# A routing chain split over three engines: tables on ScalarE, the block plan on GpSimd, another layout of the token rows

## The chip, the cores and the metric

The kernel runs on one core of one Trainium2 chip. The metric is the device time of one execution in microseconds (us); the figure given is the median of several executions. Five engines matter here: TensorE (PE, with its weight loads PEld), VectorE (DVE), ScalarE (ACT), GpSimd (POOL) and SyncE (SP, which only issues DMAs and waits).

## What is computed

3,125 nodes with 256 features go through one graph layer and then one mixture-of-experts layer.

```
xn = layernorm(x)
agg = segment_sum(xn[dst], src)              # 53,125 edges
h = relu(relu(relu((agg + w*xn) W1^T) W2^T) W3^T)
x = x + h + xn
u = layernorm(layernorm(x)) * gamma + beta   # what the experts read
logits = u Wr + br;  two largest of 8 experts, weights = softmax of the two
x = x + ffn, where
ffn = sum over the two experts e of weight_e * (gelu(u W1[e] + b1[e]) W2[e] + b2[e])
```

The rest of the text is about the step between the logits and the first expert matmul, the routing.

## The kernel before, in words

Tokens lie on T = 125 partitions by NT = 25 tiles. First come the edges (one-hot products on PE), then the small layers by five groups of five tiles, the logits, the routing, and the expert loop. The result without the expert part is written to `out` first, and the expert loop adds to it by scatter.

**Routing.** Every token makes two pairs (token, expert), k = 0 and 1. The pairs of an expert are ranked, and each expert gets whole blocks of P = 128 rows, so the last block of an expert has padding rows. There are room for NB = 56 blocks and always a multiple of four is run; with these inputs the counts per expert are 1104, 737, 999, 554, 979, 531, 618 and 728 (worked out from the reference), which are 9, 6, 8, 5, 8, 5, 5 and 6 blocks: 52, all of them used. DVE does nearly all of it in one chain of small instructions, where `done` counts an instruction on a semaphore and `settle()` waits for all counted so far:

- PE gives counts in PSUM (lines 882 and 883); DVE scans them to `tot`, rounds up to whole blocks (`floor_of`, three settled instructions, lines 955 to 959), and gets a position for every pair (`pos`), its block (`pblk`) and its place in it (`plane16`).
- For each k it makes one-hot tables over the 128 places (`oh_lane`, 3,200 wide) and the 56 blocks (`oh_blk`, 1,400 wide), and two tables of values (`oh_val`: tile number and pair number, 1,400 wide each). `pair_oh` releases 25 matmuls of PE per k (line 889), which sum into PSUM which token sits at each place of each block.
- DVE then works out per block the expert (`ebt`, `ebf`, `ebi`), the number of quads of blocks (`quads_i`), and from the PSUM result the rows to gather (`moves[..., 0]`, semaphore `slots_ready`) and, later, the rows to scatter to (`moves[..., 1]`, `sidx_ready`), `which` (the two weights' mask) and `landed`.
- A padding row gathers the one zero row behind the token rows in DRAM (row N) and must add its zero to a row that nothing else is adding to: it takes the row of the same place one block back; in the first block of an expert a token that the expert doesn't own (`spare_lane`, `oh_spare`, `spare_val`, 16 matmuls at line 932).

**Queues behind it.** `slots_ready` is waited for by POOL (which issues the gathers of expert rows as indirect DMAs, line 489), by ACT (which copies an expert's first weights, line 669) and by PE. Then each block b is: PE turns the gathered rows (line 903, after DVE's `copy_x` at line 1373 they are `xgT`), PE multiplies (line 914), DVE adds b1 (1395), ACT takes gelu (680), PE multiplies (925), DVE adds b2 and weights (1404, 1408), POOL scatters with add (497). PE's own order has the turn of block b + 1 ahead of the matmuls of block b.

**Who lets a scatter go.** SP runs `let_scatter`: block b may be scattered when the scatter of b - 2 has landed and, where `landed[b]` asks for it, that of b - 1 as well (line 420). Before, it asks for it in the first and the last block of each expert and in unused blocks:

```
landed_f[0] = max(first_col[b], first_col[b+1])     # strict: first or last block of an expert
landed_f[1] = max(landed_f[0], unused)
landed = max(16 * landed_f[1] + quads_before, 16)
```

The functions that the diff touches:

## Time and profile before

| What | Value |
|---|---|
| Median of 3 executions | 458.65 us (455.27 to 459.91) |
| The profiled execution | 461.05 us |
| Its span, first to last instruction | 458.8 us |
| Mean granted TensorE clock | 0.908 |
| PE busy | 385.8 us (84%) |
| DVE busy | 308.5 us (67%) |
| ACT busy | 222.9 us (49%) |
| POOL busy | 151.3 us (33%) |

The profile is of one execution; 2.25 us of its time lie outside the span. Busy shares are means over stages with different limits: the stage between 221 and 248 us, which the change edits, is 6% of the span. Times in the rows are microseconds from the start of the span.

### The profile page before, as it was taken

How to read it: one execution, taken by the hardware profiler on the slowest of the kernel's cores; microseconds unless marked ns; L12 is line 12 of the kernel's file. 1: busy time of each engine (PE TensorE's matmuls, PEld its weight loads, DVE VectorE, ACT ScalarE, POOL GpSimd, SP SyncE). 2: the span in 40 equal slices, each digit the busy share in tenths (PEclk: the TensorE clock that was granted, in tenths of full speed). 3: DMA queues.
4: the chain of work that ended last, by engine and by line, in shares of the span. 5: the costliest groups of instructions: out<-in, count | busy, mean ns of one | idle time of the engine just before them, and what ended most of it. 6: DMA issues, size and time to landing. Idle time of an engine off the chain costs nothing.

```text
span 458.8 us, 13297 instructions
## 1 busy us (share of the span) xinstructions
PE 385.8 (84%) x4360; PEld 350.3 (76%) x4361; DVE 308.5 (67%) x875; ACT 222.9 (49%) x352; POOL 151.3 (33%) x142
## 2 busy tenths in 40 slices
PE   0897489999999778997045999999999999999970
PEld 0786379999999747767034999999999999999960
DVE  2857799899996654455896666666666656666640
ACT  2358267788888328555002544444444444344410
POOL 4050000000000050000005357586777587666551
PEclk9999559999999988796555999999999999999995
DMA  9610079999999928992902134443544445344341
GB/s 213 153 40 18 0 144 182 191 218 220 217 220 219 185 56 306 388 355 75 265 0 59 36 59 72 69 71 66 80 80 69 69 69 80 61 73 72 49 56 13
DMA packets 111151, 55.84 MB, mean 122 GB/s; under 512 B 86336, under 2 KB 106861, under 8 KB 110998
## 3 DMA queue, kind: packets, MB, share of 16 engines
q1 hardware_dynamic: 97900, 38.62, 34.0%
q0 software_dynamic: 11264, 14.98, 20.4%
q10 hardware_dynamic: 1962, 1.92, 1.6%
q8 instruction: 14, 0.23, 0.2%
q14 instruction: 11, 0.09, 0.1%
HBM read 21.35 MB, written 13.67 MB: 76 GB/s over the span
## 4 chain that ended last, share of the span: by engine, by line
PE 72%; issue 6%; ACT 6%; DMA 5%; SPq 4%; DVE 4%; POOL 0%; ACTq 0%; DVEq 0%; POOLq 0%
PE psum L914 21%; PE psum L925 19%; PE psum L786 8%; PE psum L777 8%; PE psum L833 3%; PE psum L717 3%; PE psum L903 3%; SPq L299 2%; PE psum L708 2%; DVE res L1136 2%; DMA b_rows<-in_L_ffn_b_dram 2%; PE psum L855 2%; SPq L391 2%; ACT cts L591 1%; DMA token_rows<-tok 1%
## 5 line engine op out<-in xcount | busy, mean ns | idle before, releaser
L914 PE MATMUL psum<-xgT,w_now 128*128 128x128 f32 x832 | 103.0, 278 | 0.6 <-issue 0.6
L914 PEld LDWEIGHTS psum<-xgT,w_now 128*128 128x128 f32 x832 | 98.6, 194 | 1.0 <-issue 1.0
L497 POOL DMA_INDIRECT out_dram<-yb,move x52 | 81.9, 1575 | 50.7 <-issue 31.3
L925 PE MATMUL psum<-w_sb,hT 128*128 x416 | 98.5, 380 | 0.0
L591 ACT CAST cts<-psum 128x1000 bf16<-128x1000 f32 x100 | 78.4, 814 | 24.3 <-PE psum L777 23.8
L680 ACT ACTIVATE hT<-up 128x512 f32<-128x512 f32 x52 | 32.8, 632 | 103.9 <-DVE up L1395 96.0
L925 PEld LDWEIGHTS psum<-w_sb,hT 128*128 128x128 f32 x416 | 75.1, 190 | 8.6 <-issue 0.5
L786 PE MATMUL psum<-z,at 125*128 (+1 forms) x1875 | 70.3, 194 | 3.6 <-DMA at<-cts 3.5
L669 ACT COPY w_now<-w_sb 128x1024 f32 x52 | 54.4, 1047 | 29.2 <-DVE moves L1313 21.3
L786 PEld LDWEIGHTS psum<-z,at 125*128 125x128 bf16 x1875 | 64.7, 98 | 4.9 <-DMA at<-cts 2.7
L469 POOL DMA_INDIRECT gath<-edge_key_lo,start_i x10 | 12.4, 1236 | 151.7 <-PE psum L786 127.6
L777 PE MATMUL psum<-oh_col,oh_lo 128*128 128x125 bf16 x625 | 55.0, 229 | 7.6 <-DVE oh_col L1115 4.8
L489 POOL DMA_INDIRECT xg<-token_rows,move x48 | 47.1, 982 | 23.2 <-issue 16.1
L1395 DVE TENSOR_TENSOR up<-psum,b1T 128x512 f32<-128x512 f32 x52 | 36.0, 692 | 25.9 <-PE psum L914 21.6
L1404 DVE TENSOR_TENSOR yb<-psum,b_sb 128x256 f32<-128x256 f32 x52 | 22.1, 425 | 41.8 <-PE psum L925 38.7
L1115 DVE TENSOR_TENSOR oh_lo<-count_up,keyT 128x1664 bf16<-128x1664 bf16 (+1 forms) x50 | 47.3, 988 | 3.9 <-PE psum L777 3.1
L777 PEld LDWEIGHTS psum<-oh_col,oh_lo 128*128 128x128 bf16 x625 | 40.1, 103 | 9.9 <-DVE oh_col L1115 5.2
L1115 DVE TENSOR_TENSOR oh_col<-count_up,keyT 128x1638 bf16<-128x1638 bf16 (+1 forms) x50 | 46.6, 974 | 0.0
L1373 DVE TENSOR_SCALAR xgT<-psum,gamT,betT 128x128 f32<-128x128 f32 x104 | 37.7, 404 | 2.0 <-issue 1.9
L489 POOL DMA_INDIRECT xg<-token_rows,moves x4 | 5.3, 1328 | 72.9 <-DVE moves L1313 72.0
L1408 DVE TENSOR_SCALAR yb<-yb,w_row 128x256 f32<-128x256 f32 x52 | 19.6, 376 | 5.6
L903 PE MATMUL psum<-ident,xg 128*128 128x128 f32 x104 | 20.4, 279 | 1.2 <-DMA xg<-token_rows,moves 1.2
(252 smaller groups left out, 374.8 us busy)
## 6 DMA issues: line engine op xcount, KB each, us to landing
w_sb<-in_L_ffn_W_dram SPq DMA_DIRECT2D x2, 4096.0 KB, 19.2
token_rows<-tok SPq DMA_DIRECT2D x5, 564.4 KB
out_dram<-res SPq DMA_DIRECT2D x5, 560.0 KB
res<-in_x_dram ACTq DMA_DIRECT2D x3, 560.0 KB
res<-in_x_dram SPq DMA_DIRECT2D x2, 560.0 KB
b_sb<-in_L_ffn_b_dram SPq DMA_DIRECT2D x1, 1024.0 KB, 22.1
out_dram<-yb,move POOLq DMA_INDIRECT x52
at<-cts SPq DMA_TRANSPOSE x50, 3.6
```

Source lines behind the costliest of these rows:

```text
L489: pool.indirect_dma_start(out=xg[:, j, :], out_offset=None, in_=tok_dram, in_offset=bass.IndirectOffsetOnAxis(ap=index, axis=0)).then_inc( ...
L497: pool.indirect_dma_start(out=out, out_offset=bass.IndirectOffsetOnAxis(ap=move[:, (j + 2) % 4, 1:2], axis=0), in_=yb[:, j, :], in_offset= ...
L591: act.copy(cts[:, par, :, d0:d0 + nw * WD].rearrange("p h (b d) -> p b h d", b=nb), psum[:, bank:bank + nb, 0:wb * WC].rearrange("p b (d h ...
L669: act.copy(w1_now[:, j % 2, :, :].rearrange("p k h -> p (k h)"), w1_sb[:, ds(e, 1), :, :].rearrange("p a k h -> p (a k h)")).then_inc(w1_c ...
L777: last = pe.matmul(psum[:, bank_of(c) + i // 4, (i % 4) * WC:(i % 4 + 1) * WC], oh_lo[:, par, q, :], oh_col[:, par, q, 0:WC], start=True, ...
L786: last = pe.matmul(acc[:, h * F1:(h + 1) * F1], at[0:T, par, h, :], z3[:, ds(kt, 1), k, :].rearrange("p a f -> p (a f)"), start=False, sto ...
L903: last = pe.transpose(psum[:, 6 + j % 2, k * P:(k + 1) * P], xg[:, j, k * P:(k + 1) * P], ident[:])
L914: last = pe.matmul(psum[:, j % 2, c * P:(c + 1) * P], w1_now[:, j % 2, k, c * P:(c + 1) * P], xgT[:, j % 2, k, :], start=(k == 0), stop=(k ...
L925: last = pe.matmul(psum[:, 4 + j % 2, 0:D], hT[:, j % 2, k, :], w2_sb[:, ds(e, 1), k, :].rearrange("p a h -> p (a h)"), start=(k == 0), st ...
L1115: dve.tensor_tensor(to[:, par, q0:q1, :].rearrange("p q (n w) -> p q n w", w=2), counts.unsqueeze(1).broadcast_to(shape), keys.unsqueeze(2 ...
L1373: last = dve.tensor_scalar(xgT[:, j % 2, k, :], psum[:, 6 + j % 2, k * P:(k + 1) * P], gamT[:, k:k + 1], betT[:, k:k + 1], ALU.mult, ALU.add)
L1395: dve.tensor_tensor(up[:, j % 2, :, :], psum[:, j % 2, :].rearrange("p (c n) -> p c n", n=P), b1T[:, ds(e, 1), :].rearrange("p a c -> p (a ...
```

## The change

- `floor_of` (three settled instructions) becomes two: a number is added whose float32 grid is 128, so that the sum rounds to whole blocks, and is then taken off. Block numbers are carried in rows (multiples of 128).
- `tot` gets a column of zeros in front, which spares a subtraction; the two k are done in one instruction of double width (`own_rank`, `pos`).
- The one-hot table of blocks is written straight into `oh_val` (index 2, also used for k = 1 as a third summed value, which marks the second pair). ACT, not DVE, multiplies it by the partition number (`oh_val[.., 1]`, signalled by `pair_act`); DVE multiplies it by the tile number. PE's products go in three steps (`PAIR_STEPS`): all 25 tiles of k = 0 (112 columns each), 13 and then 12 tiles of k = 1 (168 columns each), into PSUM bank 3 instead of 6.
- POOL, which had only indirect DMAs here, does the block plan in 61 small instructions with 13 waits on itself between: the expert of each block, quads, the spare tables, what kind each block is, `landed`. It starts at `ranked_ready` and ends with `plan_ready`, and its gathers come behind that in its queue. PE, ACT, SP and one step of DVE wait for `plan_ready`.
- The token rows in DRAM begin at row T; rows 0 to T - 1 are zeros (written as 125 rows by SP in place of one), so that a padding row (tile 0) gathers a zero row without a correction.
- Padding rows borrow the row two blocks back (one block back in the second block of an expert). `landed` is then strict in the first block of an expert, in a second block that is also the last, and in unused blocks; no longer in other last blocks.
- Three more constant tables are set up at the start by POOL; some tiles change place in SBUF.

The diff, cut: of the routing chain on DVE only the added lines stand.

```diff
+MAGIC_P = MAGIC * P
+MAGIC_4P = MAGIC * 4 * P
...
-        tok_dram = nc.dram_tensor("token_rows", [N + 1, DW], F32, kind="Internal").ap()
+        tok_dram = nc.dram_tensor("token_rows", [T + N, DW], F32, kind="Internal").ap()
...
+        PAIR_STEPS = ((0, 0, NT), (1, 0, 13), (1, 13, NT))
...
-        tok_t = tok_dram[0:N, :].rearrange("(t p) d -> p t d", p=T)
+        tok_t = tok_dram[T:T + N, :].rearrange("(t p) d -> p t d", p=T)
...
-            sp.dma_start(tok_dram[N:N + 1, :], zero_row[:]).then_inc(tok_stored, 16)
+            sp.dma_start(tok_dram[0:T, :], zero_rows[:]).then_inc(tok_stored, 16)
...
             sp.wait_ge(sidx_ready, 1)
+            sp.wait_ge(plan_ready, 1)
             sp.wait_ge(res_stored, 32 * NG)
...
+            done, settle, start, st = chain(pool, link_plan)
+
+            pool.wait_ge(ranked_ready, 1)
+            ends_of, rank = blk[:, 2, :], rt[2]
+            for e in range(NX):
+                done(pool.tensor_scalar(begun_by[:, e, :], first_row[:], ends_of[:, e:e + 1], None, ALU.is_ge))
+            done(pool.tensor_scalar(quads_f[:, 0:1], ends_of[0:1, NX - 1:NX], 2.0 * P - 0.5, MAGIC_4P, ALU.add, ALU.add))
+            done(pool.tensor_tensor(spare_lane[:, 0], tot[0:T, :, NT].unsqueeze(1).broadcast_to([T, 2, NX]), rank[:, 0:2, :],
+                                    ALU.subtract))
+            settle()
+            done(pool.tensor_tensor(some_by[:, 0:4, :], begun_by[:, 0:4, :], begun_by[:, 4:8, :], ALU.add))
+            done(pool.tensor_scalar(quads_f[:, 1:2], quads_f[:, 0:1], MAGIC_4P, 0.25 / P, ALU.subtract, ALU.mult))
+            settle()
+            done(pool.tensor_tensor(some_by[:, 4:6, :], some_by[:, 0:2, :], some_by[:, 2:4, :], ALU.add))
+            done(pool.tensor_scalar(quads_i[:], quads_f[:, 1:2], -3.0, None, ALU.add))
+            settle()
+            done(pool.tensor_tensor(expert_of[:], some_by[:, 4, :], some_by[:, 5, :], ALU.add))
+            done(pool.tensor_tensor(spare_lane[:, 1], spare_lane[:, 0], tok_id[:, 0, :].unsqueeze(2).broadcast_to([T, 2, NX]),
+                                    ALU.add))
+            settle()
+            done(pool.tensor_scalar(ebi[:], expert_of[0:1, :], float(NX - 1), None, ALU.min))
+            done(pool.memset(kind[:, 0, 0:1], 1.0))
+            done(pool.tensor_tensor(rise[:], expert_of[:, 1:NB], expert_of[:, 0:NB - 1], ALU.subtract))
+            done(pool.tensor_scalar(kind[:, 1, :], first_row[:], ends_of[:, NX - 1:NX], None, ALU.is_ge))
+            done(pool.tensor_scalar(kind[:, 2, :], first_row[:], ends_of[:, NX - 1:NX], None, ALU.is_lt))
+            done(pool.tensor_tensor(owns16[:, 1:NX, :], begun_by[0:T, 0:NX - 1, :], begun_by[0:T, 1:NX, :], ALU.subtract))
+            done(pool.tensor_scalar(owns16[:, 0, :], begun_by[0:T, 0, :], -1.0, 1.0, ALU.mult, ALU.add))
+            settle()
+            done(pool.tensor_scalar(kind[:, 0, 1:NB], rise[:], 1.0, None, ALU.min))
+            for t in range(2):
+                done(pool.tensor_scalar(spare_val[:, t], owns16[:], tok_id[:, 1, t:t + 1], None, ALU.mult))
+            done(pool.tensor_scalar(spare_lane[:, 0], sel[:, 0:2, :], float(2 * P), None, ALU.mult))
+            settle()
+            done(pool.tensor_tensor(kind[:, 3, :], kind[:, 0, :], kind[:, 2, :], ALU.mult))
+            done(pool.tensor_tensor(spare_lane[:, 2], spare_lane[:, 0], spare_lane[:, 1], ALU.add))
+            settle()
+            done(pool.tensor_tensor(kind[:, 4, :], kind[:, 2, :], kind[:, 3, :], ALU.subtract))
+            done(pool.tensor_scalar(base_row[:, 0, :], kind[:, 1, :], part[:], None, ALU.mult))
+            for t in range(2):
+                for e in range(NX):
+                    last = pool.tensor_scalar(oh_spare[:, t, e, :], count_up[0:T, :], spare_lane[:, 2, t, e:e + 1], None, ALU.is_equal)
+            last.then_inc(spare_ready, 1)
+            settle()
+            done(pool.memset(kind[:, 5, 0:1], 0.0))
+            done(pool.memset(strict[:, 0, NB - 1:NB], 1.0))
+            done(pool.tensor_tensor(kind[:, 5, 1:NB], kind[:, 4, 1:NB], kind[:, 3, 0:NB - 1], ALU.mult))
+            done(pool.tensor_scalar(base_row[:, 1, :], kind[:, 4, :], -float(T), None, ALU.mult))
+            done(pool.tensor_scalar(base_row[:, 2, :], kind[:, 3, :], -float(2 * N), None, ALU.mult))
+            settle()
+            done(pool.tensor_tensor(kind[:, 6, :], kind[:, 4, :], kind[:, 5, :], ALU.subtract))
+            done(pool.tensor_tensor(base_row[:, 3, :], base_row[:, 0, :], base_row[:, 1, :], ALU.add))
+            done(pool.tensor_tensor(strict[:, 0, 0:NB - 1], kind[0:1, 5, 0:NB - 1], kind[0:1, 0, 1:NB], ALU.mult))
+            done(pool.tensor_tensor(strict[:, 1, :], kind[0:1, 3, :], kind[0:1, 1, :], ALU.add))
+            settle()
+            done(pool.tensor_tensor(base_row[:, 4, :], base_row[:, 2, :], base_row[:, 3, :], ALU.add))
+            done(pool.tensor_tensor(strict[:, 2, :], strict[:, 0, :], strict[:, 1, :], ALU.add))
+            settle()
+            done(pool.tensor_scalar(strict[:, 3, :], strict[:, 2, :], 1.0, 16.0, ALU.min, ALU.mult))
+            settle()
+            done(pool.tensor_tensor(strict[:, 4, :], strict[:, 3, :], quads_before[:], ALU.add))
+            settle()
+            pool.tensor_scalar(landed[:], strict[:, 4, :], 16.0, None, ALU.max).then_inc(plan_ready, 1)
+            pool.wait_ge(plan_ready, 1)
             pool.wait_ge(slots_ready, 1)
...
+            for k in range(2):
+                act.wait_ge(blk_oh, k + 1)
+                act.activation(oh_val[:, k, 1].rearrange("p t b -> p (t b)"), oh_val[:, k, 2].rearrange("p t b -> p (t b)"),
+                               ACT.Copy, scale=part[0:T, :]).then_inc(pair_act, 1)
+
             act.wait_ge(L["experts"], 48)
-            act.wait_ge(slots_ready, 1)
+            act.wait_ge(plan_ready, 1)
...
-            pe.matmul(psum[:, 6, 0:2 * NB], ones16[0:1, :], zeros16[:, 0:2 * NB], start=True, stop=True)
-            for k in range(2):
-                pe.wait_ge(pair_oh, k + 1)
-                for t in range(NT):
-                    last = pe.matmul(psum[:, 6, 0:2 * NB].rearrange("p (v b) -> p v b", v=2), oh_lane[:, k, t, :],
-                                     oh_val[:, k, :, t, :], start=False, stop=True, skip_group_check=True)
+            pe.matmul(psum[:, 3, 0:3 * NB], ones16[0:1, :], zeros16[:, 0:3 * NB], start=True, stop=True)
+            for i, (k, t0, t1) in enumerate(PAIR_STEPS):
+                pe.wait_ge(pair_act, k + 1)
+                pe.wait_ge(pair_oh, i + 1)
+                for t in range(t0, t1):
+                    last = pe.matmul(psum[:, 3, 0:(2 + k) * NB].rearrange("p (v b) -> p v b", v=2 + k), oh_lane[:, k, t, :],
+                                     oh_val[:, k, 0:2 + k, t, :], start=False, stop=True, skip_group_check=True)
                 last.then_inc(pair_mm, 1)
 
 
             pe.wait_ge(L["experts"], 48)
-            pe.wait_ge(slots_ready, 1)
+            pe.wait_ge(plan_ready, 1)
...
-            pe.wait_ge(spare_dve, 2)
+            pe.wait_ge(spare_ready, 1)
...
+            done(dve.memset(tot[:, :, 0], 0.0))
...
+                done(dve.tensor_tensor_scan(tot[:, e, 1:NT + 1], ones[:, 0:NT], total[:, :, e], 0.0, ALU.mult, ALU.add))
+            settle()
+            done(dve.tensor_scalar(blk[:, 0, :], tot[:, :, NT], P / 2 - 0.5, MAGIC_P, ALU.add, ALU.add))
+            done(dve.tensor_tensor(rt[2][:], psum[0:T, 4, 0:NT * NX].rearrange("p (t e) -> p t e", e=NX),
+                                   tot[0:T, :, 0:NT].rearrange("p e t -> p t e"), ALU.add))
+            settle()
+            done(dve.tensor_scalar(blk[:, 1, :], blk[:, 0, :], MAGIC_P, None, ALU.subtract))
+            settle()
+            done(dve.tensor_tensor_scan(blk[:, 2, :], ones[:, 0:NX], blk[:, 1, :], 0.0, ALU.mult, ALU.add))
+            settle()
+            dve.tensor_tensor(blk[:, 3, :], blk[:, 2, :], blk[:, 1, :], ALU.subtract).then_inc(ranked_ready, 1)
+            dve.wait_ge(ranked_ready, 1)
+            done(dve.tensor_tensor(own_rank[:], mask[:], rt[3][:].unsqueeze(1).broadcast_to([T, 2, NT, NX]), ALU.mult))
+            settle()
+            done(dve.tensor_reduce(pos[:], own_rank[:], AX.X, ALU.add))
+            settle()
+            done(dve.tensor_scalar(pblk[:], pos[:], 0.5 - P / 2, MAGIC_P, ALU.add, ALU.add))
+            settle()
+
+            done(dve.tensor_scalar(pblk16[:], twice(pblk[:]), MAGIC_P, 1.0 / P, ALU.subtract, ALU.mult))
+            done(dve.scalar_tensor_tensor(plane16[:], twice(pblk[:]), MAGIC_P, twice(pos[:]), ALU.subtract, ALU.subtract))
+            settle()
+
+            def over(v, n):
+                return v.unsqueeze(2).broadcast_to([T, v.shape[1], n // 2, 2])
+
+            def counts(table, nt, n):
+                return table[0:T, 0:n].rearrange("p (n w) -> p n w", w=2).unsqueeze(1).broadcast_to([T, nt, n // 2, 2])
+
+            def halves_of(v):
+                return v.rearrange("p t (n w) -> p t n w", w=2)
+
+                dve.tensor_tensor(halves_of(oh_val[:, k, 2]), counts(count_up, NT, NB), over(pblk16[:, k], NB),
+                                  ALU.is_equal).then_inc(blk_oh, 1)
+            for k, t0, t1 in PAIR_STEPS:
+                dve.wait_ge(blk_oh, k + 1)
+                dve.tensor_tensor(halves_of(oh_val[:, k, 0, t0:t1]), halves_of(oh_val[:, k, 2, t0:t1]), over(tile16[:, t0:t1], NB),
+                                  ALU.mult)
+                dve.tensor_tensor(halves_of(oh_lane[:, k, t0:t1]), counts(count_down, t1 - t0, P), over(plane16[:, k, t0:t1], P),
+                                  ALU.is_equal).then_inc(pair_oh, 1)
+            done(dve.memset(slot[:, 1, 0:1], 0.0))
+            done(dve.memset(slot[:, 2, 0:2], 0.0))
+
+            dve.wait_ge(pair_mm, len(PAIR_STEPS))
+            tile_no, node, second = (psum[:, 3, v * NB:(v + 1) * NB] for v in range(3))
+            done(dve.tensor_copy(slot[:, 7, :], node))
+            settle()
+            dve.scalar_tensor_tensor(moves[:, 0:NB, 0], tile_no, float(T), slot[:, 7, :], ALU.mult, ALU.add).then_inc(slots_ready, 1)
+            done(dve.scalar_tensor_tensor(slot[:, 0, :], tile_no, float(T), slot[:, 7, :], ALU.mult, ALU.add))
+            done(dve.tensor_copy(which[:, :, 1], second))
+            done(dve.tensor_scalar(which[:, :, 0], second, -1.0, 1.0, ALU.mult, ALU.add))
+            dve.wait_ge(plan_ready, 1)
+            settle()
+            done(dve.tensor_tensor(slot[:, 1, 1:NB], slot[:, 0, 0:NB - 1], kind[:, 5, 1:NB], ALU.mult))
+            done(dve.tensor_tensor(slot[:, 2, 2:NB], slot[:, 0, 0:NB - 2], kind[:, 6, 2:NB], ALU.mult))
+            settle()
+            done(dve.tensor_tensor(slot[:, 3, :], slot[:, 1, :], slot[:, 2, :], ALU.add))
+            settle()
+            done(dve.tensor_tensor(slot[:, 4, :], slot[:, 3, :], base_row[:, 4, :], ALU.add))
+            done(dve.scalar_tensor_tensor(slot[:, 5, :], psum[:, 2, 0:NB], -1.0, slot[:, 4, :], ALU.add, ALU.max))
+            settle()
+            done(dve.scalar_tensor_tensor(slot[:, 6, :], tile_no, 0.0, slot[:, 5, :], ALU.is_equal, ALU.mult))
+            settle()
+            dve.scalar_tensor_tensor(moves[:, 6:NB + 6, 1], slot[:, 0, :], -float(T), slot[:, 6, :], ALU.add, ALU.max).then_inc(sidx_ready, 1)
```

## Rows read from the trace of the kernel before

**Rows 1.** Windows: length, busy PE, PEld, DVE, ACT, POOL, PE clock, DMA, GB/s.

```profile
221.30:232.40 11.10, 0.34 (x3) 0.11 (x2) 10.35 (x36) 0.00 (x0) 0.00 (x0) 0.50 0.66 185
...
251.90:442.40 190.50, 190.48 (x1325) 177.12 (x1324) 119.18 (x404) 85.14 (x102) 124.99 (x97) 1.00 0.43 67
```

**Rows 2.** Chain that ended last, 203 to 252 us: start, length, what.

```profile
224.79 4.99 DMA token_rows<-tok
...
243.14 3.65 DMA xg<-token_rows,moves
```

**Rows 3.** Timeline of DVE, 221 to 248 us: start, length, line, operation.

```profile
222.38 0.17 DVE L955 TENSOR_SCALAR blk<-tot 128x8 f32<-128x8 f32 x1
...
224.49 0.37 DVE L1254 TENSOR_TENSOR rt<-rt,blk 125x200 f32<-125x200 f32 x1
...
227.99 1.82 DVE L1283 TENSOR_TENSOR oh_lane<-count_up,plane 125x3200 bf16<-125x3200 bf16 x1
229.74 0.88 DVE L1284 TENSOR_TENSOR oh_blk<-count_up,pblk 125x1400 bf16<-125x1400 bf16 x1
...
235.71 0.88 DVE L1287 TENSOR_TENSOR oh_val<-oh_blk,pairno 125x1400 bf16<-125x1400 bf16 x1
...
239.27 0.22 DVE L1304 COPY slot<-psum 128x56 f32<-128x56 f32 x1 [0.61 <-PE psum L889]
...
240.90 0.22 DVE L1313 SCALAR_TENSOR_TENSOR moves<-slot 128x56 int32<-128x56 f32 x1
...
241.13 0.85 DVE L1317 TENSOR_TENSOR owns<-ebt 125x392 bf16<-125x392 f32 x1
...
243.05 1.23 DVE L1332 TENSOR_TENSOR oh_spare<-count_up,spare_lane 125x2048 bf16<-125x2048 bf16 x1
...
247.46 0.73 DVE L1373 TENSOR_SCALAR xgT<-psum,gamT,betT 128x128 f32<-128x128 f32 x2
```

**Rows 4.** Timeline of PE, 221 to 252 us.

```profile
236.65 2.51 PE L889 MATMUL psum<-oh_val,oh_lane 125*128 125x112 bf16 x25 [1.74 <-DVE oh_val L1287]
...
247.04 0.69 PE L903 MATMUL psum<-ident,xg 128*128 128x128 f32 x2 [1.22 <-DMA xg<-token_rows,moves]
248.33 3.54 PE L914 MATMUL psum<-xgT,w_now 128*128 128x128 f32 x16 [0.60 <-issue]
```

**Rows 5.** Timeline of POOL around the first gathers.

```profile
241.39 1.45 POOL L489 DMA_INDIRECT xg<-token_rows,moves  x1 [72.03 <-DVE moves L1313]
243.14 1.97 POOL L489 DMA_INDIRECT xg<-token_rows,moves  x1 [0.30 <-issue]
245.41 0.95 POOL L489 DMA_INDIRECT xg<-token_rows,moves  x1 [0.30 <-issue]
```

**Rows 6.** Timeline of POOL in the first six microseconds.

```profile
1.04 0.13 POOL L434 IOTA part<- 128x1 f32 x1
1.12 0.65 POOL L436 IOTA key_thr<- 128x625 f32 x1
...
4.62 0.47 POOL L461 IOTA ex_m<- 125x200 f32 x1
```

**Rows 7.** Groups of ACT by form: count, busy us, mean ns.

```profile
L669 ACT COPY w_now<-w_sb 128x1024 f32 x52 | 54.4, 1047 | 29.2 <-DVE moves L1313 21.3 <-issue 4.7
L680 ACT ACTIVATE hT<-up 128x512 f32<-128x512 f32 x52 | 32.8, 632 | 103.9 <-DVE up L1395 96.0 <-issue 7.9
```

**Rows 8.** Timeline, 432 to 459 us: the last two scatters and moves.

```profile
443.31 0.16 DVE L1378 COPY move<-moves 128x2 int32 x1
444.26 1.54 POOL L497 DMA_INDIRECT out_dram<-yb,move  x1 [1.91 <-DVE move L1378]
...
445.33 0.15 DVE L1378 COPY move<-moves 128x2 int32 x1
448.98 1.54 POOL L497 DMA_INDIRECT out_dram<-yb,move  x1 [3.18 <-SPq L423]
```

**Rows 9.** The same end in the chain of waits: start, length, what.

```profile
444.26 3.79 DMA out_dram<-yb,move
```

More of the change, by code:

```diff
@@ L451, in _ @@
             pool.memset(zeros16[:], 0.0).then_inc(c_more, 1)
-            pool.memset(zero_row[:], 0.0).then_inc(c_more, 1)
+            pool.memset(zero_rows[:], 0.0).then_inc(c_more, 1)
             pool.memset(quads_before[:, 0:1], 0.0).then_inc(c_more, 1)
@@ L1323, in _ @@
-            for t in range(2):
-                last = dve.tensor_scalar(spare_val[:, t], owns16[:], tok_id[:, 1, t:t + 1], None, ALU.mult)
-            last.then_inc(spare_dve, 1)
-            settle()
-            done(dve.scalar_tensor_tensor(spare_lane16[:], sel[:, 0:2, :].rearrange("p t e -> p (t e)").unsqueeze(2).broadcast_to(
-                [T, 2 * NX, 2]), float(2 * P), spare_lane[:, 1].rearrange("p t e -> p (t e)").unsqueeze(2).broadcast_to(
-                [T, 2 * NX, 2]), ALU.mult, ALU.add))
```

141 lines of the change are left out of this document (30 added, 111 removed).

## The prediction

> **What bounds the kernel now.** I read the windows first. From 251.9 to 442.4 us PE is busy 190.48 of 190.50 us at full clock [rows 1]: the expert loop is bound by PE alone, and nothing that the change does to scatters or to other engines' load can shorten it. In the stretch of the routing PE works 0.34 of 11.1 us while DVE is busy 10.35 [rows 1]; the granted clock is 0.50, the lower of the two levels. So the change can pay at three places only: when the first expert matmul starts (248.33 [rows 4]), what follows the last one, and nothing between. The chain of waits shows the same: the last store of token rows has landed at 229.78, and then nothing of weight lies in it until the second gather at 243.14 [rows 2]; between them POOL waits for `slots_ready`, which DVE's instruction at 240.90 gives [rows 3]. The store isn't next in line unless `slots_ready` moves 11 us forward.
>
> **DVE up to the ranks.** Before, rounding starts at 222.38, the ranks are added at 224.49 and the first large table starts at 227.99 [rows 3]. A small settled instruction costs about 0.2 us start to start, one of 125x200 about 0.40 [rows 3]. After: the first rounding step overlaps with adding the ranks (PSUM source, about 0.6), then three small ones (0.6): `ranked_ready` at about 223.65. Then 0.40; the two double-width ones, for which I take 0.6 each (0.37 holds some 0.16 of fixed cost); rounding 0.2; block and place 0.4: the tables start at about 225.9, 2.1 us earlier.
>
> **The tables and PE.** A table of 1,400 is 0.8 us start to start, one of 3,200 1.75 [rows 3]. Before there are two of 3,200 and six of 1,400: 8.6 us, 227.99 to 236.59. After, DVE has two and four: 1.75 x 2 + 0.8 x 4 = 6.7, and 0.2 for a split, so 225.9 to 232.8; the first hand-over to PE is after three of 1,400 and one of 3,200 (225.9 + 2.4 + 1.75 = 230.1). ACT's share is from two groups: 1024 columns cost 1.047 us and 512 cost 0.632 [rows 7], 0.81 ns a column and 0.22 fixed, so 1.35 us for 1,400; two in a row from 226.8 end at 229.5, ahead of 230.1. That is hidden by 0.6 us; without the cover it would cost what exceeds it. PE takes 2.51 us for 25 products of 112 columns at the lower clock [rows 4]; for k = 1 there are 168 columns, half as many again: 3.7 us. PE is late next: 230.1 + 2.5 + 3.7 = 236.4 (before 236.65 + 2.51 = 239.16). Behind it DVE had nine instructions from 239.27 to 241.12 [rows 3] and now has two settled ones, 0.5 us: **`slots_ready` at about 237.0, 4.1 us earlier.**
>
> **POOL's plan.** This is the added cost, and it stands ahead of the gathers in POOL's own queue; ACT's weight copies, PE's turns, SP's scatter leave and the later half of DVE's chain wait for it too. It starts at 223.7. I count 61 instructions over about 5,400 columns in all (3,970 with one input, among them 16 of 128 columns for `oh_spare` and two of 448; 1,445 with two), and 14 waits. The trace before has no such arithmetic on POOL; the nearest rows write only. A one-column iota is followed 0.08 us later, 625 columns take 0.65 us (1.0 ns a column), 200 columns of a two-level pattern 0.43 to 0.47 (2.1 ns) [rows 6]. Lower end: 5.4 + 61 x 0.08 = 10.3 us. Upper end: 5.4 x 2.1 + 61 x 0.13 = 19.3 us. I take 1.0 ns for one input, 2.1 for two, 0.08 fixed and 0.09 for each wait: 4.0 + 3.0 + 4.9 + 1.2 = **13.1 us**, nearer to the low end because most of them are plain rows like the 625. The Trainium skill (GPSIMD Engine Reference, § 3.1 Elementwise) measures about 2.6 cycles of 1.2 GHz an element with two inputs; an estimate by that page has 3.1 in place of my 3.0 us. No row here shows such an instruction.
>
> **Do DVE and POOL run side by side?** The first gather took 1.45 us and the second 1.97, the third 0.95 [rows 5]. The first began 0.26 us into a DVE instruction with two SBUF inputs that ended at 241.98, and is 0.50 too long; the second began just after the 2,048 wide compare had, which ended at 244.28, and is 1.02 too long against 1.14 left of it [rows 3]. Both fit a POOL instruction standing still until DVE's is over. I therefore take it that POOL's plan stands still while DVE runs with two SBUF inputs, and from 223.7 to 232.8 that is 0.37 + 0.6 + 0.25 and all the tables, 6.7: 7.9 us. Whether POOL waits or, now and then, DVE does, the sum is alike. **`plan_ready` is at 223.7 + 7.9 + 13.1 = 244.7**, and POOL's plan, not `slots_ready` at 237, is the last to come. Ends: 241.9 and 250.9. If POOL isn't held up, the same terms give 236.8. The rule that speaks against the change is in the Trainium skill (SBUF, State Buffer, § Who interferes with whom): a DVE instruction with two SBUF inputs and a GpSimd one that reads SBUF exclude each other for the whole instruction. By that rule `plan_ready` is at 244.7; the trace agrees as far as two gathers show it (0.50 and 1.02 us too long).
>
> **From the plan to the first expert matmul.** Before: 0.27 us to the first gather, then 1.45 + 0.30 + 1.97, landed at 246.79 (1.68 after the issue's end), turned, and the matmul 248.33, held last by DVE's `copy_x` at 247.46, which stood behind the long tail of the chain [rows 2 to 5]. After, the spare compare is no longer beside the gathers, so 0.27 + 0.95 + 0.30 + 0.95 + 1.68 + 0.25 + 0.65 = 5.05. DVE's rest behind `plan_ready` is seven settled instructions, 1.75 us, and one wait for PE's 16 spare products (0.9), all done before the first rows land. The first matmul is at 244.7 + 5.05 = 249.8, **1.4 us later** than before.
>
> **The end.** Scatter 51 waited for SP until 448.98, which waited for scatter 50 to land (444.26 + 3.79) [rows 8, 9]. Block 51 is the sixth of the last expert: strict before, not after. It then goes 0.79 us after its move, as scatter 50 did: 445.48 + 0.79 = 446.27, **2.7 us earlier**. POOL is done with scatter 50 at 445.80, so that isn't in the way. The other strict waits go or stay without effect, since PE never stood in that stretch [rows 1].
>
> **At nothing:** 125 zero rows instead of one are 129 KB more on SP's queue at 207 us, where SP idles until 216 and nobody waits for them; three iotas more lie in POOL's idle time before 27 us; the memset ahead of `sel` is under 0.06 us.
>
> **Sum.** +1.4 - 2.7 = -1.3 us for POOL work W = 13.1; in general W - 14.4. Against the profiled execution, 461.05 becomes 459.75; that execution is 2.4 above the median, so the median 458.65 becomes 457.3.
>
> **The rivals.**
> 1. *POOL is not held up* (it gets in between the tables, or costs near 10 us): for it speaks that only two slow gathers argue for the hold; against it that both match to 0.1 us. `plan_ready` comes by 237 to 238, `slots_ready` decides, the matmul starts at 242.3, -6.0 and -2.7: 450.0; with 3 us more of plan 453. Chance 0.28.
> 2. *POOL's small instructions are dear.* The plan's place is in front of the gathers, so each further microsecond moves the expert loop by one. It is slower than before from W = 14.4, and by 1% from W = 19; the upper end 19.3 gives +4.9, 463.5. For it speaks that a settled pair on POOL pays a full latency that iotas in a row don't show. Chance 0.12 for over 1%.
> 3. *It doesn't do what it says at the end:* the last scatter stays held, by scatter 49 or by the queue, and the 2.7 us don't come: 460.0. Chance 0.07, as the last move and the free queue are both in the rows.
>
> The forecast itself (POOL's plan decides, W between 10.3 and 18) has 0.53: 454.5 to 462.
>
> **Chances and range.** About 1% (4.6 us) is what a measurement of this kernel can tell from no change. Faster by more: nearly all of rival 1 and the low edge of the forecast, 0.30. Slower by more: 0.12. Within: 0.58. Leaving out a tenth on each side, the range is 449.5 to 462.5.
>
> **What the profile would show.** `ranked_ready` near 223.7 by POOL's first compare; the first large table at 225.9; ACT's two products of 1,400 at 1.35 us; PE's second series 3.7 us; DVE's write of the gather rows by 237; POOL's last plan instruction at 244.7 and its 61 instructions stretched while tables are made; gathers of 0.95; first expert matmul 249.8; last scatter 0.8 us after its move. The prediction fails if POOL ends its plan before 238 or after 250, or if DVE's tables are stretched instead by POOL, which would move both ends.

## The result and the profile after

The changed kernel took 472.79 us in the median of 10 runs (467.44 to 477.0), the one before 459.73 in its 10; the ratio is 1.027 (1.021 to 1.032). Medians here are of all executions, and ratios leave out those that were over 1.5% above the fastest of their kernel. It is slower by some 12 us, where the forecast was 1.3 us less, too little to tell from no change, and the range ended at 462.5.

The start of routing, DVE's first scan, lies at 221.47 us in the trace of before and at 222.90 in the one of after, and between 216 and 228 in the traces of the experiments, whose work ahead of it is the same. I don't know why. I therefore read each trace from its own first scan on. "Gather rows" is the end of DVE's write of them, "matmul" the start of the first expert matmul, "loop" from there to the end of the last matmul, "scatter" from there to the issue of the last scatter; all us.

| Kernel | gather rows | matmul | loop | scatter | first scan to end |
|---|---|---|---|---|---|
| before | 19.65 | 26.86 | 195.93 | 4.72 | 237.33 |
| after | 14.91 | 39.99 | 196.28 | 2.88 | 249.00 |

So the routing on DVE did what it was to do (4.7 us shorter), the end is 1.8 us shorter, and the first matmul is 13.1 us later. In the windows view of after (length, busy PE, PEld, DVE, ACT, POOL, then PE clock, DMA, GB/s) the two last stretches answer to [rows 1]:

```profile
227.60:233.30 5.70, 1.53 (x17) 1.56 (x18) 5.70 (x7) 2.81 (x2) 5.65 (x4) 0.50 0.38 107
233.30:257.80 24.50, 4.01 (x36) 3.80 (x33) 1.93 (x12) 0.00 (x0) 23.02 (x53) 0.57 0.00 0
...
266.70:457.20 190.50, 190.50 (x1325) 177.33 (x1323) 120.50 (x404) 85.05 (x102) 125.38 (x97) 1.00 0.43 67
```

The loop is as before, 1,325 matmuls in 190.5 us. But from 233.3 to 257.8 POOL is busy 23.0 of 24.5 us, while PE and DVE end what they had and then stand. The chain of waits (start, length, what) names what is on the path there: POOL's own instructions, one behind the other, from DVE's ranks to the second gather:

```profile
224.88 0.18 DVE blk L1331
...
225.16 8.09 POOL begun_by L523 x8
...
239.88 2.77 POOL spare_val L548 x2
...
244.22 9.24 POOL oh_spare L558 x16
...
257.40 0.36 POOL landed L579
...
259.58 2.53 DMA xg<-token_rows,moves
```

DVE's timeline answers to [rows 3]: the rows to gather are written by 237.81. Before them DVE stood 2.94 us for PE's sums (the number in brackets); behind them come three small instructions, and then it waits 19.6 us for the last instruction of POOL's plan:

```profile
237.34 0.22 DVE L1374 COPY slot<-psum 128x56 f32<-128x56 f32 x1 [2.94 <-PE psum L969]
237.59 0.22 DVE L1376 SCALAR_TENSOR_TENSOR moves<-psum,slot 128x56 int32<-128x56 f32 x1
...
257.78 0.22 DVE L1382 TENSOR_TENSOR slot<-slot,kind 128x55 f32<-128x55 f32 x1 [19.60 <-POOL landed L579]
```

On POOL itself, groups by form (count, busy us, mean ns) give the prices of arithmetic there, which the trace of before had none of; compare [rows 6]:

```profile
L558 POOL TENSOR_SCALAR oh_spare<-count_up,spare_lane 125x128 bf16<-125x128 bf16 x16 | 9.3, 608 | 0.0
L523 POOL TENSOR_SCALAR begun_by<-first_row,blk 128x56 bf16<-128x56 f32 x8 | 8.1, 1031 | 53.2 <-DVE blk L1331 53.2
L499 POOL DMA_INDIRECT xg<-token_rows,moves x4 | 4.0, 990 | 1.3 <-issue 0.9 <-POOL landed L579 0.4
L548 POOL TENSOR_SCALAR spare_val<-owns,tok_id 125x448 bf16<-125x448 bf16 x2 | 2.8, 1402 | 0.0
L543 POOL TENSOR_TENSOR owns<-begun_by 125x392 bf16<-125x392 bf16 x1 | 0.9, 914 | 0.0
...
L541 POOL TENSOR_SCALAR kind<-first_row,blk 128x56 f32<-128x56 f32 x1 | 0.4, 442 | 0.0
...
L551 POOL TENSOR_TENSOR kind<-kind 128x56 f32<-128x56 f32 x1 | 0.3, 302 | 0.1
```

With one input and a scalar of a column, 56 columns cost 0.44 us and 448 cost 1.40: 2.5 ns a column. With two inputs, 56 cost 0.30 and 392 cost 0.91: 1.8 ns. Extended down to no column at all, these two rates leave 0.3 and 0.2 us for an instruction as such (estimates from these rows), where the prediction had 0.08. The gathers take 0.99 us in the mean and are nowhere near the 1.97 of [rows 5].

### The profile page after: what moved, and what is told of

Its sections match the earlier page's. It is cut to its first block, busy times and chain, and to the rows that moved or that the text cites. A ratio compares the mean times of both kernels' runs of the same rounds, so it can differ in the third digit from the quotient of the medians.

```text
span 471.9 us, 13327 instructions
## 1 busy us (share of the span) xinstructions
PE 387.8 (82%) x4360; PEld 351.5 (74%) x4361; DVE 299.1 (63%) x835; ACT 225.9 (48%) x354; POOL 182.3 (39%) x205
## 4 chain that ended last, share of the span: by engine, by line
PE 69%; POOL 7%; DVE 5%; DMA 4%; ACT 4%; issue 4%; SPq 3%; ACTq 0%; DVEq 0%; POOLq 0%
PE psum L994 20%; PE psum L1005 18%; PE psum L865 8%; PE psum L856 7%; PE psum L796 3%; SPq L396 3%; PE psum L983 3%; PE psum L912 2%; PE psum L934 2%; POOL oh_spare L558 2%; PE psum L787 2%; DMA b_rows<-in_L_ffn_b_dram 2%; DVE res L1216 2%; POOL begun_by L523 2%; DMA out_dram<-yb,move 1%
## 5 line engine op out<-in xcount | busy, mean ns | idle before, releaser
L865 PEld LDWEIGHTS psum<-z,at 125*128 125x128 bf16 x1875 | 63.7, 98 | 5.3 <-DMA at<-cts 2.4
L856 PE MATMUL psum<-oh_col,oh_lo 128*128 128x125 bf16 x625 | 54.0, 226 | 7.8 <-DVE oh_col L1195 4.9
L1427 DVE TENSOR_TENSOR up<-psum,b1T 128x512 f32<-128x512 f32 x52 | 36.0, 692 | 24.5 <-PE psum L994 19.4
L523 POOL TENSOR_SCALAR begun_by<-first_row,blk 128x56 bf16<-128x56 f32 x8 | 8.1, 1031 | 53.2 <-DVE blk L1331 53.2
## 6 DMA issues: line engine op xcount, KB each, us to landing
w_sb<-in_L_ffn_W_dram SPq DMA_DIRECT2D x2, 4096.0 KB, 19.3
```

The source lines that it names most:

```text
L856: last = pe.matmul(psum[:, bank_of(c) + i // 4, (i % 4) * WC:(i % 4 + 1) * WC], oh_lo[:, par, q, :], oh_col[:, par, q, 0:WC], start=True, ...
L865: last = pe.matmul(acc[:, h * F1:(h + 1) * F1], at[0:T, par, h, :], z3[:, ds(kt, 1), k, :].rearrange("p a f -> p (a f)"), start=False, sto ...
L1427: dve.tensor_tensor(up[:, j % 2, :, :], psum[:, j % 2, :].rearrange("p (c n) -> p c n", n=P), b1T[:, ds(e, 1), :].rearrange("p a c -> p (a ...
```

## The experiments

Theory A: POOL's arithmetic costs 2 to 2.6 ns a column, the plan stands ahead of the gathers in POOL's queue, and nothing else in the change costs. Its rivals: B, that DVE's tables hold POOL up and that this is the main loss; C, that something behind the plan binds; that the number of instructions, not of columns, costs; and that the two-blocks-back rule or the zero rows cost.

**1. The spare compare on DVE.**

```diff
-            for t in range(2):
-                for e in range(NX):
-                    last = pool.tensor_scalar(oh_spare[:, t, e, :], count_up[0:T, :], spare_lane[:, 2, t, e:e + 1], None, ALU.is_equal)
-            last.then_inc(spare_ready, 1)
...
+            dve.wait_ge(link_plan, 29)
+            dve.tensor_tensor(oh_spare[:].rearrange("p t e n -> p (t e) n"), count_up[0:T, :].unsqueeze(1).broadcast_to([T, 2 * NX, P]),
+                              spare_lane[:, 2].rearrange("p t e -> p (t e)").unsqueeze(2).broadcast_to([T, 2 * NX, P]),
+                              ALU.is_equal).then_inc(spare_ready, 1)
```

> The changed kernel, but the 16 compares for oh_spare (9.28 us on GpSimd in its trace) are one compare of 2,048 columns on VectorE, which has idled since 238 there. Theory A (each column of a one-input GpSimd instruction costs 2 to 2.6 ns, and the plan stands on the path up to the gathers): plan_ready comes 9.2 us earlier, the first expert matmul as well, so the kernel is 9 us faster than the changed one, about 4 us slower than before (0.9%). Rival B (VectorE's tables hold GpSimd up, and that is the main loss): the same 9.2 us go, since nothing held these 16 up; it doesn't tell A from B. Rival C (something behind the plan, ScalarE's first weight copies or the gathers, binds the first matmul): less than 9 us come back.

Measured: 461.88 us, ratio 1.013 (1.004 to 1.022); the matmul is at 33.02 us after the scan, 7.0 earlier than in the changed kernel and not 9.2. The timeline of this kernel shows where 2.1 us went:

```profile
236.73 0.22 POOL L552 TENSOR_TENSOR spare_lane<-spare_lane 125x16 f32<-125x16 f32 x1
236.98 2.29 DVE L1377 TENSOR_TENSOR oh_spare<-count_up,spare_lane 125x2048 bf16<-125x2048 bf16 x1 [4.99 <-POOL spare_lane L552]
237.03 2.41 POOL L554 TENSOR_TENSOR kind<-kind 128x56 f32<-128x56 f32 x1
239.42 0.42 POOL L555 TENSOR_SCALAR base_row<-kind,part 128x56 f32<-128x56 f32 x1
```

A POOL instruction of 56 columns that costs 0.30 us elsewhere took 2.41, and DVE had begun an instruction with two SBUF inputs 0.05 us ahead of it; POOL's ended 0.17 us after DVE's. DVE's 2.29 us seem to be what it takes alone: float32 instructions with two inputs of 200 and 400 columns take 0.37 and 0.57 us on DVE, which makes 2.2 for 2,048 (an estimate; no run has this one alone). That is the hold which the prediction took from two gathers, now on arithmetic. The Trainium skill (SBUF, State Buffer, § Who interferes with whom) has these two exclude each other for the whole instruction; here that shows as 2.1 us on POOL. Rival C falls: from the end of the plan to the matmul it is 5.2 us here and 5.1 in the changed kernel, so the path behind the plan moved with it.

**2. The 16 compares as two wide instructions on POOL.**

```diff
+            wide = [T, 2 * NX, P]
+            flat = oh_spare[:].rearrange("p t e n -> p (t e) n")
+            done(pool.tensor_tensor(flat, count_up[0:T, :].unsqueeze(1).broadcast_to(wide),
+                                    spare_lane[:, 2].rearrange("p t e -> p (t e)").unsqueeze(2).broadcast_to(wide), ALU.subtract))
+            settle()
+            pool.tensor_scalar(oh_spare[:], oh_spare[:], 0.0, None, ALU.is_equal).then_inc(spare_ready, 1)
```

> The changed kernel, but the 16 GpSimd compares of 128 columns against a scalar of a column are two instructions of 2,048 columns: a subtraction with two inputs and a compare with the constant 0. If the cost lies in the number of instructions, 9.28 us become under 4. If it lies in the columns, as theory A has it: two inputs at 1.8 ns a column (0.91 us for 392, 0.30 for 56 in the changed trace) make 3.9 us, and one input with a constant 2.2 us at 1 ns a column or 5 at 2.4, together 6 to 9: the kernel is 0 to 3 us faster than the changed one.

Measured: 476.29 us; from the scan to the matmul 40.11 us against 39.99. Groups of POOL in this kernel:

```profile
L561 POOL TENSOR_SCALAR oh_spare<-oh_spare 125x2048 bf16<-125x2048 bf16 x1 | 5.4, 5377 | 0.1
...
L558 POOL TENSOR_TENSOR oh_spare<-count_up,spare_lane 125x2048 bf16<-125x2048 bf16 x1 | 3.6, 3613 | 0.0
```

Together they take 8.99 us where the 16 took 9.28, so the kernel's time can't separate the two causes. The rows can. The compare alone, over the same 2,048 columns, takes 5.38 us in one instruction and 9.28 in 16: the 15 further starts cost 3.9 us, some 0.26 each. (A part of it, up to 0.08, may be the scalar of a column, which the wide compare doesn't have: in the changed kernel 56 float32 columns take 0.42 to 0.44 us with one and 0.35 to 0.36 with a constant.) The wide form spends that saving on the subtraction, 3.61 us, which it needs besides. So both cost: the columns, 2.6 ns with one input and 1.8 with two, and each instruction as such, 0.2 to 0.3 us. Theory A had named the columns alone, and its rival, the number of instructions, is the other half of the answer. Whether the scalar comes from a column or is a constant doesn't change the rate: 448 columns with the one and 2,048 with the other both cost 2.5 to 2.6 ns each.

**3. The plan behind the tables.**

```diff
             pool.wait_ge(ranked_ready, 1)
+            pool.wait_ge(pair_oh, len(PAIR_STEPS))
```

> The changed kernel, but GpSimd begins its plan only when VectorE has made its last table (234.4 in the changed trace instead of 225.2), so that nothing holds it up. Theory A: the plan takes 32.6 us less the 5 us for which three compares stood still, 27.6, and ends at 262, 4.3 us later than in the changed kernel; the eight first compares take 0.43 us each. Rival B (being held up is the main loss; the work alone is 13 to 19 us, as the prediction had it): it ends by 254, at least 4 us earlier than in the changed kernel. VectorE's own tables should be no faster than with GpSimd beside them if GpSimd always yields; if the two take turns, they end up to 0.5 us sooner.

Measured: 479.64 us; the matmul at 43.74 us after the scan, 3.75 later than in the changed kernel. The eight first compares there, as a group, and in the timeline three instructions of the plan, the last one among them:

```profile
L524 POOL TENSOR_SCALAR begun_by<-first_row,blk 128x56 bf16<-128x56 f32 x8 | 3.2, 413 | 63.3 <-DVE oh_lane L1366 63.3
...
235.51 3.18 POOL L524 TENSOR_SCALAR begun_by<-first_row,blk 128x56 bf16<-128x56 f32 x8 [63.31 <-DVE oh_lane L1366]
...
240.09 0.24 POOL L530 TENSOR_SCALAR quads_f<-quads_f 1x1 f32<-1x1 f32 x1
...
262.27 0.35 POOL L580 TENSOR_SCALAR landed<-strict 1x56 int32<-1x56 f32 x1
```

They take 3.18 us and not 8.09, and the whole plan 27.1 (235.51 to 262.62) and not 32.6 (225.16 to 257.75). The 16 compares of the spare table, which nothing holds up, take 9.28 us in both traces, so the two can be set side by side. Being held up costs 5.5 us, and the work alone 27.1. One column with one input still costs 0.24 us: that is the price of an instruction as such. Rival B falls as the main cause. DVE's tables took 6.98 us beside POOL and 6.89 without, so in the changed kernel DVE hardly waits (experiment 5 shows that it can). The gather rows came 1.1 us sooner here (13.77), but from PE: its second half of the pair products ran at a granted clock of 0.95 where the changed kernel's had 0.60. Why it rose earlier here isn't shown. The row of the windows view (columns as above, the clock is the third from the end):

```profile
235.30:237.30 2.00, 1.96 (x25) 1.75 (x23) 0.07 (x6) 0.00 (x0) 1.79 (x5) 0.95 0.01 4
```

**4. Last blocks wait again.**

```diff
-            done(pool.tensor_tensor(strict[:, 0, 0:NB - 1], kind[0:1, 5, 0:NB - 1], kind[0:1, 0, 1:NB], ALU.mult))
+            done(pool.tensor_tensor(strict[:, 0, 0:NB - 1], kind[0:1, 0, 1:NB], kind[0:1, 0, 1:NB], ALU.mult))
```

> The changed kernel, but the scatter of the last block of each expert waits for the one before it again, as before the change (padding rows still borrow from two blocks back). Theory A has the end of the kernel as the only place where the two-blocks-back rule pays: from the last matmul to the end of the span 14.7 us become 16.4, so 1.7 us slower than the changed kernel, nothing in the loop (190.5 us). A rival that the rule itself costs something, by scatters that overlap (5.12 us to land instead of 3.79), expects it faster than the changed kernel.

Measured: 475.36 us, the ratio to before 1.041 (1.033 to 1.050). That is more than 1.7 us above the changed kernel's 1.027, but the two were measured at different times, and experiment 2, measured beside this one and by its trace as fast as the changed kernel from the scan to the matmul, had a median of 476.29. The times can't settle it. By the trace: matmul 40.15, loop 196.00, last scatter 4.71 us after the last matmul (after 2.88, before 4.72), first scan to end 250.72 against 249.00. The rule's gain is 1.7 us here, at the end, and nothing in the loop. The rival that overlapping scatters cost more than they gain, by their later landing, falls with it.

**5. No scalars of a column on POOL.** begun_by, spare_val and oh_spare all as wide instructions:

```diff
-            for e in range(NX):
-                done(pool.tensor_scalar(begun_by[:, e, :], first_row[:], ends_of[:, e:e + 1], None, ALU.is_ge))
+            done(pool.tensor_tensor(begun_by[:], first_row[:].unsqueeze(1).broadcast_to([P, NX, NB]),
+                                    ends_of.unsqueeze(2).broadcast_to([P, NX, NB]), ALU.subtract))
+            settle()
+            done(pool.tensor_scalar(begun_by[:], begun_by[:], 0.0, None, ALU.is_ge))
```

> The changed kernel, but GpSimd's three wide steps have no scalar of a column: the eight first compares are one subtraction and one compare with 0 over 448 columns, the two of spare_val are multiplications with two inputs, oh_spare is as in spare_two_wide. By the prices of the traces so far (two inputs 0.14 us and 1.7 to 1.9 ns a column; one input 0.2 us and 2.5 ns a column): first compares 1.0 + 1.3 us and what VectorE holds them up for, instead of 8.1; spare_val 1.0 each instead of 1.4; oh_spare 9.0. plan_ready 4 to 5 us earlier than in the changed kernel, still some 8 us slower than before. If the scalar of a column were the dear thing, oh_spare would be under 4 us, but spare_two_wide has shown 9.0.

Measured: 474.80 us, one execution; in its trace the matmul is at 37.62, 2.4 us earlier than in the changed kernel, not 4 to 5. Behind the two first ones (1.11 and 1.58 us) POOL's timeline shows that it came to its small steps while DVE still made tables, and there they were held up in turn:

```profile
235.83 1.80 POOL L533 TENSOR_TENSOR some_by<-some_by 128x112 bf16<-128x112 bf16 x1
...
238.18 0.93 POOL L536 TENSOR_TENSOR expert_of<-some_by 128x56 f32<-128x56 bf16 x1
```

In the changed kernel these take 0.40 and 0.29. What was saved on one step was in part waited away on the next ones: my expectation had forgotten that. The plan takes 30.2 us from its first instruction to its last (changed kernel 32.6).

DVE waits in this trace too. POOL's wide subtraction (229.82 to 230.93) had begun ahead of DVE's product of two tables of 400 columns, and that took twice its 0.57 us:

```profile
229.82 1.11 POOL L522 TENSOR_TENSOR begun_by<-first_row,blk 128x448 bf16<-128x448 f32 x1 [54.32 <-DVE blk L1336]
230.17 1.19 DVE L1340 TENSOR_TENSOR own_rank<-mask,rt 125x400 f32<-125x400 f32 x1
```

DVE's tables took 7.64 us and not 6.98, and the rows to gather were written 15.71 us after the scan and not 14.91. So wide instructions on POOL can cost the other engine's chain as well.

**6. The plan on DVE.** All of the change but the plan on POOL. The expert of each block and the quads stand ahead of the wait for `pair_mm`; the spare tables (as before the change), the kinds of blocks and `landed` stand behind `slots_ready`:

```diff
+            done(dve.tensor_tensor(begun_by[:], first_row[:].unsqueeze(1).broadcast_to([P, NX, NB]),
+                                   ends_of.unsqueeze(2).broadcast_to([P, NX, NB]), ALU.is_ge))
...
+            done(dve.tensor_reduce(expert_of[:], begun_by[:].rearrange("p e b -> p b e"), AX.X, ALU.add))
...
+            dve.tensor_scalar(ebi[:], expert_of[0:1, :], float(NX - 1), None, ALU.min).then_inc(plan_ready, 1)
```

> The changed kernel with nothing of the plan on GpSimd: VectorE, which idled 2.9 us there while TensorE multiplied, makes the expert of each block and the quads in that idle time (448 columns for a compare, 448 for a sum, four small ones; about 2.1 us by the rows of before), and the spare tables, kinds of blocks and landed behind the write of the gather rows, as before. Theory A: from the first scan to the write of the gather rows 14.7 us as in the changed kernel (before 19.4), from there to the first expert matmul about 7.4 as before, so the matmul starts 22 us after the first scan (before 26.9, changed 40.2), and the end is 1.7 us shorter than before. Sum: 6.5 us faster than before (1.4%). A rival that something else in the change costs (zero rows, the longer sums in PSUM, scatters two blocks back): it stays within 1% of before or is slower.

Measured: 453.11 us, 0.983 (0.977 to 0.990), and measured once more: 454.16 us, 0.977 (0.968 to 0.985).

> The same kernel as dve_plan, beside dve_plan_rows_later on one chip. By the traces its routing is 4.2 us shorter than before and its end 2.7 us: 6.9 us, 1.5% faster than before, if what comes ahead of the routing is equal. The start of the first scan has moved between 216 and 228 us from trace to trace in kernels whose work ahead of it is the same, so one call's ratio may be off by 1%.

Its DVE and PE rows:

```profile
237.00 0.61 DVE L1305 TENSOR_TENSOR begun_by<-first_row,blk 128x448 bf16<-128x448 f32 x1
...
237.71 0.94 DVE L1309 TENSOR_REDUCE expert_of<-begun_by 128x56 f32<-128x448 bf16 x1
...
240.31 0.22 DVE L1326 SCALAR_TENSOR_TENSOR moves<-psum,slot 128x56 int32<-128x56 f32 x1
...
247.34 0.22 DVE L1383 SCALAR_TENSOR_TENSOR moves<-slot 128x56 int32<-128x56 f32 x1
```

The 448 columns that took POOL 3.18 us without hindrance, in eight instructions, take DVE 0.61 in one. The gather rows are written 14.77 us after the scan (before 19.65), the matmul is at 22.71 (before 26.86), the last scatter 2.01 after the last matmul (before 4.72), first scan to end 230.84: 6.5 us less than before, as expected (6.0 in the second trace). Zero rows, three sums in PSUM and two blocks back thus cost nothing that shows.

**7. The same with one block back.**

```diff
-            done(dve.tensor_tensor(slot[:, 1, 1:NB], slot[:, 0, 0:NB - 1], kind[:, 5, 1:NB], ALU.mult))
...
-            done(dve.tensor_tensor(slot[:, 2, 2:NB], slot[:, 0, 0:NB - 2], kind[:, 6, 2:NB], ALU.mult))
...
+            done(dve.tensor_tensor(strict[:, 0, 0:NB - 1], kind[0:1, 0, 0:NB - 1], kind[0:1, 0, 1:NB], ALU.max))
...
+            done(dve.tensor_tensor(slot[:, 1, 1:NB], slot[:, 0, 0:NB - 1], kind[:, 4, 1:NB], ALU.mult))
```

> As dve_plan, but padding rows borrow one block back and the last block of each expert waits for the scatter before it, as before the change. Four or five of VectorE's small instructions fewer (0.2 us each, partly under the gathers). Theory A: 4.8 us or a little more faster than before, that is up to 1.7 us slower than dve_plan.

Measured: 454.82 us, 0.987 (0.981 to 0.993). Matmul at 21.62, 1.1 us sooner than with two blocks back; last scatter at 4.70, 2.7 later; first scan to end 232.96, 2.1 us more. The rule is worth its instructions by 1.6 to 2.1 us.

**8. ACT's tables on DVE.**

ACT's two activations are gone, and in the loop over `PAIR_STEPS`:

```diff
+                if t0 == 0:
+                    dve.tensor_scalar(oh_val[:, k, 1].rearrange("p t b -> p (t b)"), oh_val[:, k, 2].rearrange("p t b -> p (t b)"),
+                                      part[0:T, :], None, ALU.mult).then_inc(pair_act, 1)
```

> As dve_plan, but VectorE and not ScalarE multiplies the one-hot table of blocks by the partition number (1,400 columns with a scalar of a column; 448 such columns took 0.39 us before, so 0.4 to 0.9 us each). Theory A: the write of the gather rows comes 0.4 to 1 us later, because the first hand-over to TensorE is later by one of them and the second hides partly behind TensorE's sums; the kernel is 0.4 to 1 us slower than dve_plan, too little for the time to tell, so the trace must. Rival (ScalarE's share is worth as much as the DVE tables it replaces): 1.8 us later.

Measured: 458.94 us in the median, the ratio to before 0.977 (0.969 to 0.985); the two kernels can't be told apart by their times. By the trace the gather rows come 0.47 us later and the matmul as well (23.18). One such table costs DVE 0.58 us for 1,400 columns, where a product of two tables costs 0.88 and ACT 1.4. ACT's help is worth half a microsecond.

**9. Rows to scatter later.** What the first two blocks don't need, from the product for `kind[:, 3]` to the wait for `sidx_ready`, stands behind the first block's `copy_x` and `next_moves`.

```diff
             next_moves(0, 0)
+            done(dve.tensor_tensor(kind[:, 3, :], kind[:, 0, :], kind[:, 2, :], ALU.mult))
...
+            dve.wait_ge(sidx_ready, 1)
```

> As dve_plan, but what is not needed for the first two blocks (kinds of blocks, the rows to scatter to, landed; some 3.6 us of small VectorE instructions) stands behind the first copy_x and not ahead of it. In dve_plan TensorE had turned the first two blocks' rows by 245.8 and waited 2.7 us for VectorE. Theory A: the first expert matmul starts 20 us after the first scan instead of 22.7, now held by the second gather's landing, and the kernel is 2.5 us faster than dve_plan, 9 us faster than before (2%). Rival: the moved instructions make copy_x of the second block late, and the second block's matmul gives back up to 2.5 us.

> The same kernel as dve_plan_rows_later. By its trace it gains 1.9 us at the first matmul and gives 1.6 back at the second, so it should be within 1 us of dve_plan_again, 1.5% faster than before. If it is 1% slower than dve_plan_again once more, the moved instructions cost something that the one trace doesn't show.

Measured: 456.77 us, 0.998 (0.994 to 1.003), and in a second measurement, beside the second of experiment 6 on one chip, 453.08 us, 0.979 (0.971 to 0.987). The matmul starts at 20.77, 1.9 us sooner than in 6, but PE's second block then stands 1.67 us for DVE:

```profile
252.66 0.38 PE L920 MATMUL psum<-ident,xg 128*128 128x128 f32 x2
254.71 2.02 PE L931 MATMUL psum<-xgT,w_now 128*128 128x128 f32 x16 [1.67 <-DVE xgT L1360]
```

First scan to end is 230.33 and 230.01, against 230.84 and 231.38 in 6: 0.5 to 1.4 us. The rival was nearly right. The first ratio is 1.5% above the one of 6 and the second is not. Why isn't shown: the two traces of this kernel differ ahead of the routing (first scan at 228.37 and 219.99) and by 0.3 us behind it, but they are one execution each. It does show that a ratio of one measurement can be off by more than its interval.

## Why the prediction was wrong

It stood or fell with one term, **the work of POOL's plan, W = 13.1 us with an upper end of 19.3**. It is 27.1 us. The step that failed is the taking of a price for arithmetic from rows of instructions that only write [rows 6], and it failed in both of its parts:

- *The instruction as such* was put at 0.08 us and is 0.2 to 0.3. A single column costs 0.24.
- *The column* was put at 1.0 ns with one input and is 2.5; with two inputs it was put at 2.1 and is 1.8.

By the measured rates the columns make 3,970 x 2.5 ns + 1,445 x 1.8 ns = 12.5 us, where I had 7.0: 5.5 us more. The rest of the 27.1, 14.6 us, is 61 instructions and 14 waits, where I had 4.9 + 1.2 = 6.1: 8.5 us more. That split is an estimate, as the rates come from a few shapes (56 bf16 columns with one input took only 0.23 us), but it makes the fixed cost the larger part of the miss. The upper end says the same: it allowed 2.1 ns for every column, 11.3 us in all and not far from 12.5, and broke on 0.13 us an instruction. I had widened the fixed cost and the rate of a write, not asked what a read and a compare cost. In the three widest steps, 3,392 columns in 26 instructions, 9.3 + 2.8 + 3.2 = 15.3 us stand against 3,392 x 1.0 ns + 26 x 0.08 = 5.5; the other 35 instructions and the waits took 11.8 us, where I had 7.6.

The Trainium skill's 2.6 cycles for two inputs (GPSIMD Engine Reference, § 3.1 Elementwise), 2.2 ns, stand against 1.8 measured.

The other terms:

- *The hold by DVE*: right in kind, 5.5 us and not 7.9. In DVE's stretch of tables three of the compares stood still (the longest 2.59 us), but POOL got in between some of DVE's, and the sum of the standing is less than the sum of DVE's instructions, which I had set equal. That DVE can wait instead, which the prediction allowed for, shows in experiment 5 alone.
- *From the plan to the matmul*: 5.05 predicted, 5.14 measured (257.75 to 262.89).
- *DVE's chain*: gather rows 15.5 us after the scan predicted (237.0 less 221.47), 14.9 measured. `ranked_ready` to the first table 2.3 predicted, 2.3 measured (225.05 to 227.38). ACT 1.41 us a table for 1.35, still hidden. PE's 50 products took 5.53 us for 6.2, its clock having begun to rise.
- *The end*: 2.7 us predicted, 1.8 in the trace of after (scatter at 2.88 instead of 4.72), 2.7 (scatter at 2.0) in eight of the nine other traces with the rule, 1.6 in the ninth. In after the last scatter wasn't kept by the one before it but by the one two back, which began late and took 5.12 us to land where [rows 9] has 3.79. In the ninth trace the same scatter took 5.32. In both cases another scatter was issued before they had landed, and behind those of 3.79 us none was. That the overlap makes them land later fits this, but wasn't tested by itself.

```profile
456.06 5.12 DMA out_dram<-yb,move
...
462.05 1.55 POOL out_dram L507
```

- *The rivals*: the second, dear small instructions, is what happened; its formula W - 14.4, corrected for the hold and the end, is 27.1 + 5.5 - 7.9 - 14.4 + 0.9 = 11.2 us against 11.7 measured from the scan on. It was given 0.12, and its price ended at W = 19.3. Its reason was the latency of a settled pair; a wait adds only some 0.1 us, and the cost is in every instruction, waited for or not. The first rival is excluded, since POOL was held up and decided when the matmul starts; the third came true in small: in two of the ten traces with the rule scatter 49 held the last one, and 0.9 and 1.1 of the 2.7 us are missing.

Not shown: why the time ahead of the first scan moves by up to 12 us from trace to trace; and whether a plan on POOL that stands behind the gathers in its queue would do no harm, which I didn't try, since DVE's own rows to scatter wait for it too.

## What to carry to other kernels

Work that moves to an engine where the profile has no like instruction has no price yet: measure such instructions, a narrow and a wide one, before their place on the path is chosen, and don't take the price of a fill or an iota for them. With 61 instructions the fixed cost of one counts for more than the rate of a column. An engine that idles isn't free when its queue holds the thing that everyone waits for: here 61 small instructions stood ahead of four gathers. And look for the idle time of the fast engine first: DVE stood 2.9 us beside PE's sums, which was enough for the part of the plan that was urgent. That version is 1.7 to 2.3% faster than the kernel before by its two ratios, and 1.3 to 1.4% (6.0 and 6.5 us) by its two traces from the first scan on; the latter is what the routing and the end give.

## What the runs showed of the hardware

- On POOL a compare or product with one SBUF input costs 2.5 to 2.6 ns a column (5.38 us for 2,048, 1.40 for 448), with two inputs 1.8 (3.61 for 2,048): in wide instructions the one with more inputs is the cheaper. An instruction of one column costs 0.24 us, and 16 compares of 128 columns cost 9.28 us where one of 2,048 costs 5.38. DVE compares 448 columns in 0.61 us where POOL takes eight times 0.41.
- A POOL instruction that started 0.05 us behind a DVE instruction with two SBUF inputs ended 0.17 us after it: 0.30 us became 2.41. The other way round, a DVE instruction with two inputs that started behind a wide POOL one took 1.19 us for 0.57.
- A scatter behind which another was issued before it had landed took 5.1 us to land in one trace and 5.3 in another; the last but one scatter, with none issued before it had landed, took 3.8. Where the last scatter had to wait for it, letting scatters overlap gave 1.8 and 1.6 us at the end, in the eight other traces 2.7.
- DVE with a scalar of a column and bf16 tables does 1,400 columns in 0.58 us, against 0.88 for the product of two tables.
